# Where a group's rows are turned and its results multiplied, between the taps of a convolution

## The edit

On TensorE `turn_rows` follows the logits without three blocks of the convolution between them, and `results` follows the last block instead of standing before the last ones. `hidden` stands where it stood. On VectorE the reading of the results moves behind the sum of the convolution's halves.

```diff
@@ VectorE, step
-                n = pick_at(q, 2)
-                if n.exists():
-                    results(n, bank[6], False)
                 if q.exists():
                     wait_quad(dve, conv2_done, q)
...
                     dve.tensor_tensor(halves, bank[7].rearrange("p (s m) -> p s m", s=2), halves, ALU.add
                                       ).then_inc(xc_t, 1)
+                n = pick_at(q, 2)
+                if n.exists():
+                    results(n, bank[6], False)
@@ TensorE, step
                     last.then_inc(logit_done, 1)
-                if q.exists():
-                    conv2(q, range(12, 15))
                 if n.exists():
                     wait_quad(pe, tr_ok, back)
                     turn_rows(n, bank[4])
                 if q.exists():
-                    conv2(q, range(15, 19))
+                    conv2(q, range(12, 19))
                 if n.exists():
                     wait_quad(pe, tz_ok, back)
                     hidden(n, bank[5])
                 if q.exists():
-                    conv2(q, range(19, 25))
+                    conv2(q, range(19, len(half_taps))).then_inc(conv2_done, 1)
                 if n.exists():
                     wait_quad(pe, w_ok, back)
                     results(n, bank[6], False)
-                if q.exists():
-                    conv2(q, range(25, len(half_taps))).then_inc(conv2_done, 1)
                 if front.exists():
```

## The program it belongs to

```python
# first layer, on the normalized x
h = relu(bn(conv1d(xc, conv1_w, 0)))
h = bn(conv1d(h, conv2_w, 8))                  # 17 taps
x_conv = relu(h + xc)
A = exp(-dist) * mask;  msg = relu(x @ w_msg.T + b_msg);  x_nmp = A @ msg
gi = concat([x_conv, x_nmp]) @ w_ih.T + b_ih;  gh = x @ w_hh.T + b_hh
r = sigmoid(gi_r + gh_r);  z = sigmoid(gi_z + gh_z);  n = tanh(gi_n + r * gh_n)
x = x + (1 - z) * n + z * x_normalized
# second layer, on the normalized x
idx = argmax(xf @ router_w.T + router_b)
h = relu(xf @ W1[idx] + b1[idx])
x = x + relu(h @ W2[idx] + b2[idx])
```

## Baseline

| | |
|---|---|
| median of 3 runs | 1002.85 us (1002.84 to 1003.45) |
| profiled execution, own time / span | 1004.85 / 1003.0 us |
| PE busy | 894.7 us (89%) |
| DVE busy | 716.4 us (71%) |
| POOL busy | 637.9 us (64%) |
| ACT busy | 464.2 us (46%) |
| mean granted clock of TensorE | 0.94 |

### One profiled run, no edit

How to read it: one execution, slowest core, us unless ns; L and a number is a source line. 1 busy time by engine, 2 the same in 40 slices (tenths; PEclk the granted TensorE clock), 3 DMA queues, 4 the chain that set the end, 5 groups by cost and what they waited for, 6 DMA issues and landing times.

```text
span 1003.0 us, 20100 instructions
## 1 busy us (share of the span) xinstructions
PE 894.7 (89%) x5990; PEld 784.2 (78%) x5990; DVE 716.4 (71%) x2391; ACT 464.2 (46%) x909; POOL 637.9 (64%) x706
## 2 busy tenths in 40 slices
PE   3899999999999999999999999999999998347771
PEld 3788888888888888888888888888888887235551
DVE  6276777777778877777777777777777777468850
ACT  3344444444445555555555555555555553023330
POOL 3545555555565777767776677777777775607775
PEclk9799999999999999999999999999999999567765
DMA  4114111111011111111111111111111111333320
GB/s 123 35 30 75 32 33 33 32 32 33 23 44 44 54 52 51 37 45 47 48 53 53 48 53 50 51 53 53 53 53 53 43 34 33 99 88 90 91 65 0
DMA packets 79515, 50.59 MB, mean 50 GB/s; under 512 B 15572, under 2 KB 75160, under 8 KB 79331
## 3 DMA queue, kind: packets, MB, share of 16 engines
q1 hardware_dynamic: 60434, 30.54, 11.5%
q0 software_dynamic: 9408, 17.16, 5.2%
q10 hardware_dynamic: 9618, 2.22, 1.3%
HBM read 30.60 MB, written 21.37 MB: 52 GB/s over the span
## 4 chain that ended last, share of the span: by engine, by line
PE 44%; POOL 16%; issue 14%; DVE 12%; ACT 7%; SPq 3%; DMA 2%; DVEq 1%; ACTq 0%; POOLq 0%
PE psum L1122 11%; PE psum L1124 9%; PE psum L1123 9%; PE psum L1132 4%; POOL sorted_rows L520 3%; DVE work L1045 3%; POOL h_lo L574 3%; POOL work L579 2%; PE psum L1162 2%; PE psum L1151 2%; PE psum L1240 2%; DMA rows_in<-sorted_rows 2%; POOL xn L460 1%; POOL rstd L457 1%; POOL out L530 1%
## 5 line engine op out<-in xcount | busy, mean ns | idle before, releaser
L1122 PE MATMUL psum<-h_hi,wt_hi 128*128 128x256 f32 x832 | 249.3, 300 | 0.0
L1124 PE MATMUL psum<-h_hi,wt_lo 128*128 128x256 f32 x832 | 238.1, 286 | 0.0
L1123 PE MATMUL psum<-h_lo,wt_hi 128*128 128x256 f32 x832 | 237.7, 286 | 0.0
L530 POOL DMA_INDIRECT out<-t_out,ids x160 | 163.0, 1019 | 79.4 <-issue 52.5
L1122 PEld LDWEIGHTS psum<-h_hi,wt_hi 128*128 128x128 f32 x832 | 157.6, 189 | 6.7 <-issue 4.2
L1124 PEld LDWEIGHTS psum<-h_hi,wt_lo 128*128 128x128 f32 x832 | 157.4, 189 | 0.0
L1123 PEld LDWEIGHTS psum<-h_lo,wt_hi 128*128 128x128 f32 x832 | 157.3, 189 | 0.0
L520 POOL DMA_INDIRECT sorted_rows<-row,slot x128 | 127.7, 998 | 43.7 <-issue 36.4
L569 POOL TENSOR_TENSOR h_lo<-h,h_hi 128x256 fp32r<-128x256 f32 x32 | 23.5, 734 | 139.3 <-ACT h_hi L722 139.3
L644 ACT ACTIVATE t_ynT<-psum 128x512 f32<-128x512 f32 x40 | 23.9, 598 | 128.4 <-PE psum L1132 128.4
L1122 PE MATMUL psum<-xnT_hi,wt_hi 128*128 128x512 f32 (+1 forms) x160 | 69.0, 431 | 4.7 <-POOL xnT_lo L563 2.8
(11 more groups left out here) (182 smaller groups left out, 2308.1 us busy)
## 6 DMA issues: line engine op xcount, KB each, us to landing
rows_in<-sorted_rows SPq DMA_DIRECT2D x160, 66.0 KB, 1.9
x_nat<-in_x SPq DMA_DIRECT2D x32, 256.0 KB, 3.4
adj_nat<-in_adj SPq DMA_DIRECT2D x32, 256.0 KB, 3.1
out<-t_out,ids POOLq DMA_INDIRECT x160
sorted_rows<-row,slot POOLq DMA_INDIRECT x128, 2.3
sorted_rows<-fill_row ACTq DMA_DIRECT2D x17, 66.0 KB, 1.6
work<-in_L_gnn_conv_w SPq DMA_DIRECT2D x1, 1088.0 KB
sorted_rows<-fill_row SPq DMA_DIRECT2D x16, 66.0 KB
```

What stands on the lines that cost most here:

```text
L530: pool.indirect_dma_start(out=out_rows[:, :], out_offset=bass.IndirectOffsetOnAxis(ap=ids[:, n.par, t:t + 1].bitcast(u32), axis=0), in_=t_ ...
L1122: pe.matmul(dst, wh, hi, start=start, stop=False)
L1123: pe.matmul(dst, wh, lo, start=False, stop=False)
L1124: return pe.matmul(dst, wl, hi, start=False, stop=stop)
```

## Forecast, written ahead of the run

The prediction took TensorE to bound the stretch; a 0.1 us saving a step against a 0.2 us wait in one step of two was put at +0.1 us a pair, about +1 us over 21 steps: 1003.8 us, 8 in 10 between 1000 and 1009.

## Measured

New time over old: 1.0307, so slower.

| | before | after |
|---|---|---|
| median | 1003.0 us (6 runs; 1002.64 to 1005.24) | 1033.89 us (6 runs; 1033.27 to 1036.02) |
| ratio, 95% interval | | 1.0307 (1.0294 to 1.0320) |
| span of the profiled execution | 1003.0 us | 1034.1 us |
| PE / DVE / POOL busy | 894.7 / 716.4 / 637.9 us | 895.1 / 741.8 / 632.2 us |
| instructions | 20100 | 20100 |

A forecast was written before the change was run, and what follows sets the result against it.

The forecast's parts named there:

- TensorE bounds the stretch: In the stretch the change touches, nearly every piece of a step in the chain of waits is a TensorE matmul.
- Fewer changes of kind of work: On TensorE, turning and results leave the middle of the convolution: 0.1 us a step saved, 0.3 if the cost after results vanishes.
- leaving the results still costs: On TensorE, the piece after the results costs about 0.20 us extra; mostly stays, paid at the turning of the next x.
- The new wait: VectorE reads bank 6 behind the convolution's 0.68 us sum; t_out ends near 609.00 instead of 608.32, when TensorE's block starts.
- One step of a pair loses 0.2 us and the other nothing: TensorE's bank 6 block: no slack in one step, about 0.2 us lost; 0.5 us slack in the other, keeping its 0.1 us.
- the places that the forecast used: Starts of TensorE's block on bank 6 in the two steps of a pair, 609.00 and 635.20, from which slack was taken.
- The sum: A pair of steps comes out at about +0.1 us; over 21 steps about +1 us, or 1003.8 us.
- The earlier sum of the convolution gives nothing back: VectorE's convolution sum, now done first, saves nothing, since TensorE doesn't wait for it.

## Looking back

### Why the prediction was wrong

The main cause of the 31 us: the change puts VectorE's cast of four token ids a partition beside GpSimd's subtraction for xnT_lo. There it lasts until the subtraction ends, 1.74 us in place of 0.17 to 0.24, and the instruction that reads bank 6 and writes t_out stands right behind it. So TensorE waits for that bank in each of 21 steps, 1.7 us in its weight loads and 1.3 us in its matmuls. This is shown three ways, against 1003.3 us for the kernel before: with the cast alone moved back ahead of the convolution's sum the changed kernel took 1004.96 us (1.0020 of before); with the cast behind the read of bank 6 it took 1004.0 us (1.0011); and with GpSimd's subtraction left out, the changed order took 992.66 us and the old order 992.89 us, the same within their spread.

- **TensorE bounds the stretch.** This held before the change, with 44% of the chain of waits for TensorE and 12% for VectorE. After it TensorE has 14% of the chain of waits, and VectorE 32%: the bound moved.
- **Fewer changes of kind of work save 0.1 us a step, and leaving the results still costs.** About right for TensorE's new order by itself: with VectorE's order as before, the kernel took 1002.28 us, 0.9979 of before (0.9964 to 0.9994), 0.1 us a step over 21 steps. The turning of the next x and adj, which follows the results there, took 1.02 us in place of 0.87. In the full change the saving isn't seen: 18 like steps took 500.3 us with it, and 500.0 us with VectorE's new order alone.
- **The new wait: "t_out would end near 609.00", 0.68 us later than before.** This is the step that failed. It moved the reading of the results by the length of the convolution's sum, and took every other duration as it stood. The cast between the two, 0.17 to 0.24 us in nearly all steps before, isn't named in it, nor is what GpSimd does at its new place. In the timeline after, t_out ends 2.3 us behind the end of the sum (625.76 to 628.02), not 0.7 us. The forecast had a loss of 0.2 us in one step of two; measured were 1.6 us a step on average over 18 steps.
- **One step of a pair loses 0.2 us and the other nothing.** This is about right for a kernel in which the cast stays short. With the cast moved back ahead of the sum, TensorE waited for t_out in 11 of 21 steps, and the kernel was 0.1 to 0.2 us a step slower than with TensorE's new order alone (the forecast had 0.1 on average). The forecast of 1003.8 us comes near the time of that kernel (1004.96 us), not of the one in question. The slack was in truth smaller than forecast, since the weights of the block on bank 6 are loaded ahead of the places that the forecast used, 609.00 and 635.20:

```profile
608.61 0.19 PEld L1122 LDWEIGHTS psum<-nmp_hi,wt_hi 128*128 128x128 f32 x1
634.81 0.19 PEld L1122 LDWEIGHTS psum<-nmp_hi,wt_hi 128*128 128x128 f32 x1
```

- **The sum: +0.1 us a pair, +1 us in all.** The step that loses 0.2 us should also have kept its saving of 0.1 us, and the pair then comes to 0. This is a slip of 1 us in a miss of 30.
- **The earlier sum of the convolution gives nothing back.** No run showed a gain from it: with the subtraction left out, the new order and the old one took the same time.

The trace of before could have warned. In one step of it, the first with results, the subtraction happened to fall on this very cast, which took 1.26 us there in place of 0.17:

```profile
318.55 1.32 POOL L563 TENSOR_TENSOR xnT_lo<-xnT,xnT_hi 128x512 fp32r<-128x512 f32 x1 [1.92 <-ACT xnT_hi L686]
318.64 1.26 DVE L930 CAST ids<-rows_in 128x4 int32<-128x4 f32 x1
```

In nearly every step a VectorE operation on four numbers a partition takes 1.31 us beside a GpSimd operation on SBUF, and ends with it:

```profile
616.76 1.31 DVE L1027 TENSOR_TENSOR std<-veps,rstd 128x4 f32<-128x4 f32 x1
...
616.62 1.42 POOL L574 TENSOR_TENSOR h_lo<-h_less,h_hi 128x576 fp32r<-128x576 f32 x1 [1.12 <-ACT h_hi L735]
```

This operation has 26.1 us of VectorE's busy time in the stretch from 318 to 850 us, in 20 instances, while the convolution's sum, which reads PSUM, kept its 0.68 us beside the subtraction (608.24 and 608.49). And the subtraction began at 608.49, 0.25 us behind the place near 608.24 that the move gave to the cast. By the recorded times alone a cast of 0.17 us would just have ended before it, so these two numbers were a warning and not yet a forecast.

The Trainium skill, "SBUF — State Buffer", section "Who interferes with whom", says that VectorE and GpSimd share a pair of SBUF ports that one of them holds for a whole instruction while the other is fully blocked, and that operations with two SBUF inputs, and casts in a mode that uses both ports, are among those that contend. The traces agree: the cast (1.74 us), the two-input operation (1.31 us) and xc_lo (1.36 us, with the cast moved ahead) each ran on until GpSimd's instruction had ended or longer, and t_out, with one input in PSUM, did not (0.68 us). No run here shows which mode the cast ran in.

What stays open: the change as a whole took 1.0307 of before (1.0294 to 1.0320), and VectorE's new order alone 1.0291 (1.0271 to 1.0311). These can't be told apart, so that TensorE's saving is lost in the full change rests on one profile of each (500.3 and 500.0 us over 18 steps). What part GpSimd's DMA issue just ahead of the subtraction has in holding the cast, told below, was not tested by itself.

### What to carry to other kernels

Before an instruction is moved in VectorE's order, look at what GpSimd does at the new place, and at which of the moved instructions have all their operands in SBUF: their length can become that of their neighbour, however few elements they touch. Look also at what stands behind them. With the long cast behind the instruction that freed the bank the kernel took 1004.0 us, and with it ahead 1033.89 us. A small conversion that nothing else needs at once belongs outside the path on which a bank comes free.

### What the runs showed of the hardware that was not expected

- A GpSimd issue of an indirect DMA held up the cast too, when the cast began late in it. With the subtraction left out, the changed order's cast began 0.56 us behind the start of an issue (620.43, issue 619.87 to 620.84) and ended with it, at 0.41 us. It was so in 20 of the 21 steps, with casts of 0.32 to 0.41 us. Where the cast began within 0.07 us of the issue's start (607.56 in the kernel before, issue 607.50 to 608.47) it took 0.17 us.
- In the changed kernel the two hold-ups follow one another. The cast is recorded as beginning 0.43 us ahead of the subtraction (625.68 and 626.11), and VectorE's instruction before it ended at 625.76, so it had 0.35 us, twice its usual length, and was held up all the same. An issue ran from 625.12 to 626.09, and the subtraction began 0.02 us behind the issue's end. The 19 long casts all lie like this, and ended 0.03 to 0.05 us behind the subtraction. The Trainium skill, "Perfetto Trace Analysis", section "GPSIMD Engine Instruction", advises to treat a GpSimd span in a profile as unreliable; no run here measures how far a recorded start is off.
- Leaving out a 1.3 us subtraction a step won 10 us in all (12 to 13 us in the profiled spans), all of it ahead of the first cast of ids. In the stretch from 60 to 300 us TensorE had waited 6.2 us for a routing result of VectorE (onehot) and 1.9 us for the sum of the convolution; without the subtraction it waited 0.4 us in all, in either order. A part of the profiled difference isn't of this kind: in the first 60 us the granted clock was 0.91 in the profile of the kernel before and 1.00 in both without the subtraction, but also 1.00 in the profiles of three kernels that had it.
